# VectorE's order of work in the setup of the edge groups: two compares moved between the ranks, the rank one-hots and their product

### Which function is being tuned?

```python
h = jnp.maximum(_layernorm(x, axis=-1), 0.0)
x = x + _L0_gnn_ref(h, edge_attr_64, src, dst, ...)   # msg = h[src] + edge_feats
h = jnp.maximum(_layernorm(x, axis=-1), 0.0)
x = x + _L1_gnn_ref(h, edge_index, edge_attr_8, ...)  # msg = MLP(x[src], x[dst], edge_attr)
h = jnp.maximum(_layernorm(x, axis=-1), 0.0)
x = x + _L2_gnn_ref(h, src, dst, ...)                 # two layers: mean of h[src] by dst
h = jnp.maximum(_layernorm(x, axis=-1), 0.0)
x = x + _L3_gnn_ref(h, edge_index, ...)               # degree-normalised sum of h[row] by col
```

### Which lines change?

Only VectorE's order of work in the main block of `cells_setup` is changed. The cell one-hots of cell r + 2 are now written directly behind the rank and ahead of the rank one-hots (function `cells_of`, compare at line 924 of the changed kernel). The low-digit compare is written between the rank one-hots and their product (function `low_rows_hot`, line 934), and works on cell r - 3 instead of r - 2, so that VectorE has one more body at the end. What they compute, the buffers and the semaphores are the same.

```diff
+                    def cells_of(it, r):
+                        g0 = it * step
+                        if within(it, r, -4, step):
+                            hold(dve, s_mats, g0 + (r - 3))
+                        nc.vector.tensor_tensor(
+                            cell_of[r % 4], lanes[:, 0:PAGES].unsqueeze(1).to_broadcast([P, CELL_TILES, PAGES]),
+                            over(page[:, bass.ds((g0 + r) * CELL_TILES, CELL_TILES)], PAGES),
+                            ALU.is_equal).then_inc(s_cell, 1)
+
+                    def low_rows_hot(it, r):
+                        k = r % 4
+                        if within(it, r, -4, step):
+                            hold(dve, s_out[k], (it + r // 4) * 16)
+                        hold(dve, s_low_rows[r % 2], it * (16 * step // 2) + (r // 2 + 1) * 16)
+                        nc.vector.tensor_scalar(rows[k].bitcast(FP8), low_rows[r % 2], next_id[:, :], None,
+                                                ALU.is_equal, saturate=False).then_inc(s_hot, 1)
...
                             nc.vector.tensor_scalar(rank, top, MARK, None, ALU.subtract).then_inc(s_rank, 1)
+                        if within(it, r, 2, step):
+                            cells_of(it, r + 2)
+                        if within(it, r, 0, step):
                             hold(dve, s_rank, g0 + (r + 1))
...
                                 over(rank, CAP), ALU.is_equal).then_inc(s_rank_hot, 1)
+                        if within(it, r, -3, step):
+                            low_rows_hot(it, r - 3)
+                        if within(it, r, 0, step):
                             hold(dve, s_rank_hot, g0 + (r + 1))
...
                                 ALU.mult).then_inc(s_slots, 1)
-                        if within(it, r, 2, step):
-                            if within(it, r, -2, step):
-                                hold(dve, s_mats, g0 + (r - 1))
-                            nc.vector.tensor_tensor(
-                                cell_of[(r + 2) % 4], ...
                         if within(it, r, 0, step):
                             spill_slots(it, r)
-                        if within(it, r, -2, step):
-                            k = (r - 2) % 4
...
-                            nc.vector.tensor_scalar(rows[k].bitcast(FP8), low_rows[r % 2], ...
-
-                    over_cells(dve, body, 2, 2, step)
+                    over_cells(dve, body, 2, 3, step)
```

More of the change, by code:

```diff
@@ L948, in body @@
                                 ALU.mult).then_inc(s_slots, 1)
-                        if within(it, r, 2, step):
-                            if within(it, r, -2, step):
-                                hold(dve, s_mats, g0 + (r - 1))
-                            nc.vector.tensor_tensor(
-                                cell_of[(r + 2) % 4], lanes[:, 0:PAGES].unsqueeze(1).to_broadcast([P, CELL_TILES, PAGES]),
-                                over(page[:, bass.ds((g0 + (r + 2)) * CELL_TILES, CELL_TILES)], PAGES),
-                                ALU.is_equal).then_inc(s_cell, 1)
                         if within(it, r, 0, step):
                             spill_slots(it, r)
-                        if within(it, r, -2, step):
-                            k = (r - 2) % 4
[L960 to L964, removed]
-                    over_cells(dve, body, 2, 2, step)
+                    over_cells(dve, body, 2, 3, step)
                 @block.tensor
```

### Where does the old version spend its time?

The page is one execution under the profiler, slowest core; times in us unless marked ns, Lnnn a source line. Parts: engine busy times, 40 slices in busy tenths (PEclk is TensorE's granted clock), DMA queues, the critical chain, the costliest instruction groups (busy, mean ns, idle before and its releaser), DMA issues. The chain is left out here.

```text
span 8392.1 us, 233180 instructions
## 1 busy us (share of the span) xinstructions
PE 4773.5 (57%) x79177; PEld 3915.3 (47%) x79178; DVE 4437.4 (53%) x12947; ACT 2019.8 (24%) x3234; POOL 3358.8 (40%) x3400
## 2 busy tenths in 40 slices
PE   1222222222444445444545777858877689977897
PEld 1222222222244444444444666645555556664665
DVE  4334343344655544455447888866777413551255
ACT  1111111111311111111110000025433355425543
POOL 5777777777077777777770000001000010001000
PEclk7556655555766666666666788769998799978999
DMA  2222222222033323333221322336543366526654
GB/s 86 59 58 61 59 60 58 58 59 53 17 95 90 90 88 89 90 90 89 88 75 48 92 87 87 91 132 227 197 144 132 124 234 214 188 83 243 227 199 163
DMA packets 310092, 928.23 MB, mean 111 GB/s; under 512 B 85284, under 2 KB 110500, under 8 KB 278425
## 3 DMA queue, kind: packets, MB, share of 16 engines
q1 hardware_dynamic: 175524, 794.74, 27.9%
q0 software_dynamic: 107552, 114.03, 6.1%
q10 hardware_dynamic: 26656, 16.06, 0.6%
HBM read 724.40 MB, written 200.13 MB: 110 GB/s over the span
## 5 line engine op out<-in xcount | busy, mean ns | idle before, releaser
L556 POOL DMA_INDIRECT store<-table,store x3136 | 3137.5, 1000 | 1038.4 <-issue 955.1
L709 PE MATMUL ps_all<-store 128*128 128x65 bf16 (+1 forms) x18816 | 996.3, 233 | 1704.3 <-DVE store L628 1545.2
L709 PEld LDWEIGHTS ps_all<-store 128*128 128x128 bf16 x18816 | 949.0, 124 | 1755.8 <-issue 1755.8
L1227 PE MATMUL ps_all<-store 128*128 128x192 bf16 x13416 | 1482.0, 253 | 208.8 <-issue 82.3
L1297 ACT CAST store<-ps_all 128x768 bf16<-128x768 f32 x1350 | 1076.5, 798 | 1277.1 <-PE ps_all L1379 1206.2
L1227 PEld LDWEIGHTS ps_all<-store 128*128 128x128 bf16 x13416 | 1073.4, 99 | 522.8 <-issue 499.2
L1255 POOL DMA_INDIRECT store<-table_b,spill_row x225 | 213.5, 949 | 2134.6 <-PE ps_all L1379 1973.0
L731 PE MATMUL ps_all<-wide,store 128*128 x9408 | 511.5, 236 | 807.4 <-DVE store L644 807.4
L1323 DVE TENSOR_SCALAR store<-lanes,turned 128x256 bf16<-128x256 bf16 x4446 | 887.0, 281 | 26.9 <-DVE turned L1319 22.5
L731 PEld LDWEIGHTS ps_all<-wide,store 128*128 128x128 bf16 x9408 | 480.9, 127 | 832.9 <-issue 832.5
L628 DVE TENSOR_SCALAR store<-lanes,place_of 128x256 bf16<-128x256 bf16 x3136 | 690.4, 303 | 62.9 <-DVE place_of L624 62.0
(11 more groups left out here) (235 smaller groups left out, 5417.1 us busy)
## 6 DMA issues: line engine op xcount, KB each, us to landing
store<-pairs_d SPq DMA_DIRECT2D x150, 1664.0 KB, 7.0
pairs_d<-store SPq DMA_DIRECT2D x75, 1664.0 KB, 6.2
store<-in_dst_rows SPq DMA_DIRECT2D x196, 512.0 KB
store<-lows_d SPq DMA_DIRECT2D x75, 784.0 KB, 4.9
store<-in_edge_attr SPq DMA_DIRECT2D x196, 256.0 KB, 2.7
store<-table,store POOLq DMA_INDIRECT x3136, 2.4
store<-cells_d SPq DMA_DIRECT2D x114, 392.0 KB, 3.7
turned<-cells_d SPq DMA_DIRECT2D x111, 392.0 KB
```

The source lines that it names most:

```text
L556: nc.gpsimd.indirect_dma_start(rows_f[:, g % SLOTS, j, :], None, table, bass.IndirectOffsetOnAxis(ap=src[:, g * TILES + j:g * TILES + j + ...
L709: last = nc.tensor.matmul(ps_pair[r % 2][:, b * width:(b + 1) * width], onehot[r % 2][b][:, j, :], value[r][:, j, i, 0:width], start=(b == ...
L1227: last = nc.tensor.matmul(to, pairs_hot[k][:, q, half * P:(half + 1) * P], rows[:, q, :] if q < SLOT_TILES else spill, start=(q == 0), sto ...
```

### How long did it take before?

| | us |
|---|---|
| median of 3 runs | 8393.72 |
| lowest, highest | 8385.75, 8405.17 |
| profiled execution, its own time | 8393.79 |
| its span in the trace | 8392.1 |
| VectorE busy | 4437.4 (53%) |
| TensorE busy, matmul | 4773.5 (57%) |
| GpSimd busy | 3358.8 (40%) |
| main block of `cells_setup`, first VectorE instruction to the end of its last | 4495.95 to 5537.07 |

### Faster or slower?

Change in run time: -0.72%.

| | us |
|---|---|
| changed kernel, median of 4 runs (lowest, highest) | 8336.33 (8330.5, 8340.73) |
| kernel before, median of 4 runs (lowest, highest) | 8396.99 (8385.75, 8405.17) |
| ratio, 95% interval | 0.9928 [0.9911, 0.9945] |
| profiled execution of the changed kernel, own time and span | 8340.73, 8339.0 |

The changed kernel is faster, and the time lies in the range that was given (8332 to 8382), near its fast end.

The account below looks back on a forecast made before the run. VectorE with its own latencies was taken to bound the changed stage. Gains of 40.3 and 5.3 us, less 3.5 and 0.7, gave 41 us, so 8393.8 became 8353 us, range 8332 to 8382.

Parts of the forecast that it names:

- Point 1: Rank to next VectorE instruction: 0.43 us becomes 0.25 looped, 0.15 unrolled; gains 0.18 us in 64 cells, 0.28 in 9.
- Point 2: Rank one-hots to next instruction: start to start falls to 0.77 us; gains 0.45 us in 64 looped cells, 0.35 in 8 unrolled.
- Point 3: What the moved instructions leave behind: L891's wait costs nothing; less cover at the loop's end costs 0.22 us 16 times, 3.5 us.
- The bare row: Nearest row of a loop's end behind short cover: 1.40 us idle against 0.54, 0.86 more; the forecast took the lower quarter.
- Point 4: New waits on TensorE: the moved cell compare has 1.5 to 2.2 us spare, the next L926 1.8 us.
- the short cells: Two short cells at the start and one at the end, nearer to waiting for TensorE: 0.7 us put down.
- A: Rival, behind the rank: wait and address show in full, 0.26 us idle stays; gain 28 us, 8366 us; chance 0.17.
- B: Rival, at the loop's end: costs 0.86 to 1.77 us each, 14 to 28 us instead of 3.5; 8363 to 8377; chance 0.07.
- C: Rival, VectorE's gaps: the engine empties itself, wait or no wait, so no gain; 8394, or 8397 with loop's end; chance 0.07.
- D: Rival: TensorE becomes the bound if its clock drops to 0.5; 1.2 us a cell more, +84 us, 8478; chance 0.04.

Follow-up runs that it names:

- the small fillers: One small unread VectorE instruction added behind the rank and one behind the rank one-hots, on the kernel before: 8389.86 us against 8391.17, ratio 1.0000.
- The cell one-hots alone: Only the cell one-hots moved behind the rank, low-digit compare at its old place, against the kernel before: 8373.32 us against 8391.17, ratio 0.9983.
- the larger comparison: The unmodified changed kernel timed and profiled again against the kernel before: median 8345.06 us of 5 runs against 8391.17 of 23, ratio 0.9943.
- the product in the overflow part: Changed kernel with the product of rank one-hots and values moved between the overflow part's first two instructions: 8324.44 us, ratio 0.9906 to the kernel before.

### Why was the prediction right, and where it was off?

**What bounds the stage**: right. VectorE with its own latencies did, and still does; each single move leaves the other gap as it was, the small fillers cost nothing, and one more repetition of TensorE's products leaves the cell at 13.05 us.

**Point 1, the rank's latency**: right in kind, too small. 0.43 became 0.20 us on the average of 73 cells, 16.5 us in all, where 0.25 looped and 0.15 unrolled were taken, 14.0 us. The cell one-hots alone gave 16.1. The mis-sized part is what the sequencer shows behind the rank, and the unrolled cells at the end tell which piece. There the compare stands behind the same wait but needs no instruction for its address (cell 70):

```profile
5417.94 0.17 DVE L953 TENSOR_SCALAR store<-store 128x21 f32<-128x21 f32 x1
5418.04 2.35 DVE L924 TENSOR_TENSOR store<-lanes,wide 128x2100 bf16<-128x2100 bf16 x1
```

It starts 0.09 us behind the rank on the average of cells 68 to 72, like a neighbour without a wait. In the looped cells it is 0.21. So the met wait showed nothing and the address instruction 0.12 us: the 0.10 put down for the address was about right, the 0.15 under it, read from L903 to L907, was too much.

**Point 2, the one-hots' latency**: 1.21 became 0.77 us in 72 cells, 31.9 us against 31.6 expected.

**Point 3**: the loop's end costs 0.60 - 0.43 = 0.17 us, a little more behind the first pass (0.66) and nothing behind the last, so 15 times and 2.6 us in all, where 3.5 were put down for 16. The bare row, 0.86, was a poor guide; that the low quarter came close is luck in part, since no row gave it. L891 behind the product costs nothing, as said. Not foreseen is a wait that the kernel before had in the second cell of each pass,

```profile
DVE store L895 <- DVE store L891: 4.4, 16, 0.5
```

where L891 to L895 takes 0.43 instead of 0.32 us. It is gone in the changed kernel (2 us), and in the runs with the compare moved or the small instructions added, but not with the cell one-hots alone. Why it was there is open.

**Point 4, the new waits**: right for the looped cells. TensorE's rows in the changed kernel, beside the earlier trace rows:

```profile
4700.85 0.18 PE L985 MATMUL ps_all<-store,turned 128*128 128x21 bf16 x1 [2.78 <-DVE store L952]
...
4707.16 1.58 PE L1017 MATMUL ps_all<-store,turned 128*128 128x490 bf16 x10
...
4711.03 0.69 PE L1046 MATMUL ps_all<-store 128*32 128x16 bf16 x21
```

The last product ends at 4711.72, 11.4 us after the flag, and the cell compare that waits for it starts at 4713.90: 2.2 us spare, within the 1.5 to 2.2 given. Of the 0.7 us for the short cells 0.17 were used: behind cell 2, L915 to the maxima takes 0.60 us in an unrolled body, and the maxima start 0.14 us after TensorE's last rank product. In the second profile of the changed kernel even that is absent. Another 0.37 us stands where nobody looked: the flag of cell 72 starts 0.87 us behind L947 instead of 0.51, with VectorE itself named as releaser. Every run with the low-digit compare moved and the overflow product in place shows it, the kernel before and the cell one-hots alone do not; the cause is open. The tail grew by 0.8 us.

**The sum**: 41 expected, 48.3 in the stage: 2.5 from point 1, 2 from L895, 1 from points 3 and 4 that cost less, and 1 from a term that the sum left out: cell 2 loses its low-digit compare (1.8 us), which moves to the tail, where VectorE waits for loads anyway and 0.8 us of it show. The sum was made against 8393.8 and gave 8353; of the 17 us by which the measured 8336 lies under that, 7 are the stage's and the rest is spread between executions, which is luck. On the 46 us of the larger comparison the sum was short by 5.

**The rivals.** A (the small gap stays) fell: 0.21 us in the looped cells. B fell at the loop's end: 0.17 us. C, the engine emptying itself, fell twice over: the moves worked, and 150 added instructions cost nothing. The Trainium skill's rule in "VectorE: DVE Perf Modes", section "Rules for kernel authors", to count operations and not semaphores, doesn't hold for dependent instructions here: the count is the same in both kernels, and 48 us went. D fell: with VectorE's cell shorter the clock in 4530 to 5350 us was 0.81 against 0.80, too near to tell them apart, since the small instructions, with TensorE's work as before, show 0.75. Nor did more work lower it below that: 0.88 with 21 more matmuls in each cell, 0.80 with 63 more.

### What carries over to other kernels?

Where an engine is 90% busy and its idle time is released by itself, look at the order, not at the work: here two neighbours of which the second reads the first took 0.23 to 0.45 us more from start to start than independent ones, and an independent instruction between them took that time over, all but 0.12 us where its own address had to be set behind two short instructions. Each gap can be priced alone from start-to-start times, and what the filler leaves behind (a wait that it covered, a loop's end) priced with it. Before shortening one engine's chain, work out how many microseconds the next engine has to spare; doubling a piece of its work tells it directly.

### What did the runs show that was not expected?

- Parts of the program that no kernel changed differed between executions by more than 10 us (first maxima at 4507 and 4518 us in two profiles of the same kernel), while the changed stage repeated within 0.2 us. For a change of 0.5% the stage in one trace says more than a handful of whole runs.
- TensorE's granted clock in the stage (4530 to 5350 us) was 0.80 before, 0.81 in both profiles of the changed kernel, 0.88 with 21 more products in each cell and 0.80 with 63 more, so it doesn't simply rise with the work. Where it was 0.88 the 21 products took 30 us more busy time in 820, and not the 71 that 63 times their 1.13 us would give. Each is one trace, and no run varied the clock alone.
- A wait and an address in front of an instruction cost nothing behind a short one in the looped cells with the product in the overflow part (0.09 us from start to start), and the address 0.12 us behind flag and rank. That a wait of the engine just before makes the difference is argued, not shown.
